# Attention shares scaled on ScalarE, and two steps reordered, in the opening of a four-layer kernel on 8 cores

## The edit

Three things are changed. ScalarE makes the shares, as a copy scaled by the reciprocal; VectorE keeps only the reciprocal, and the counts of the waits are set to that. `largest_weights(0)` on VectorE moves from ahead of the first diagonals to behind layer 0's block diagonals. On GpSimd `mixed_bias(0)` moves ahead of `split_low(1)`.

```diff
--- before.py
+++ after.py
@@ -230,8 +230,8 @@
         pool_const, ident_ok, blocks_ok, spread_ok, iota_ok, member_ok, pads_ok, same_ok, zero_ok = (
             sem(n) for n in ("pool_const", "ident_ok", "blocks_ok", "spread_ok", "iota_ok", "member_ok", "pads_ok",
                              "same_ok", "zero_ok"))
-        net_mm, net_act, att_dve, rep_mm = (
-            [sem(f"{n}{part}") for part in range(2)] for n in ("net_mm", "net_act", "att_dve", "rep_mm"))
+        net_mm, net_act, att_dve, rep_mm, shares_ok = (
+            [sem(f"{n}{part}") for part in range(2)] for n in ("net_mm", "net_act", "att_dve", "rep_mm", "shares_ok"))
         ctx_mm, ctx_ok, rep_ok, diag0_ok, diag_ok, mix_mm, bd_ok = (
             sem(n) for n in ("ctx_mm", "ctx_ok", "rep_ok", "diag0_ok", "diag_ok", "mix_mm", "bd_ok"))
         mb_ok, mb_hi_ok, mb_lo_ok = (sem(n) for n in ("mb_ok", "mb_hi", "mb_lo"))
@@ -535,9 +535,9 @@
                 m = TURNED[i]
                 if i == 0:
                     pool.wait_ge(in_mix[0], 32)
-                    pool.wait_ge(att_dve[0], 5)
+                    pool.wait_ge(att_dve[0], 4)
                 else:
-                    pool.wait_ge(att_dve[1], 7)
+                    pool.wait_ge(att_dve[1], 5)
                     pool.wait_ge(mb_hi_ok, i)
                     pool.wait_ge(mb_lo_ok, i)
                 g.tensor_tensor(bias_terms.rearrange("p (s o) -> p s o", s=SAMPLES),
@@ -582,8 +582,8 @@
 
             constants()
             split_low(0)
+            mixed_bias(0)
             split_low(1)
-            mixed_bias(0)
             split_low(2)
             split_low(3)
             diagonal(1)
@@ -686,6 +686,13 @@
                     s.activation(atte[:, m, :], attx[:, m, :], ACT.Exp,
                                  accum_out=atts[:, m:m + 1]).then_inc(net_act[part], 1)
 
+            def attention_shares(part):
+                act.wait_ge(zero_ok, 2)
+                act.wait_ge(att_dve[part], 2 + len(NETS[part]))
+                for m in NETS[part]:
+                    s.activation(shares[:, m, :, 0:EXPERTS], atte[:, m, None, :].broadcast_to((SAMPLES, 2, EXPERTS)),
+                                 ACT.Copy, scale=attr[:, m:m + 1]).then_inc(shares_ok[part], 1)
+
             def context_out():
                 act.wait_ge(ctx_mm, 1)
                 s.activation(conv_bias[:, :], bank["YB"][:, 0:SAMPLES], ACT.Copy).then_inc(ctx_ok, 1)
@@ -847,8 +854,10 @@
             networks_second_out(1)
             warm_exp()
             attention_exps(0)
+            attention_shares(0)
             split_high(1)
             attention_exps(1)
+            attention_shares(1)
             mixed_bias_high(0)
             split_high(2)
             split_high(3)
@@ -1097,16 +1106,11 @@
                     v.tensor_scalar(attx[:, m, :], lgs[:, m, :], attm[:, m:m + 1], None,
                                     ALU.subtract).then_inc(att_dve[part], 1)
 
-            def attention_shares(part):
+            def attention_sums(part):
                 n = len(NETS[part])
                 ms = slice(NETS[part][0], NETS[part][-1] + 1)
                 dve.wait_ge(net_act[part], 3 * n)
-                dve.wait_ge(zero_ok, 2)
                 v.reciprocal(attr[:, ms], atts[:, ms]).then_inc(att_dve[part], 1)
-                dve.wait_ge(att_dve[part], 2 + n)
-                for m in NETS[part]:
-                    v.tensor_scalar(shares[:, m, :, 0:EXPERTS], atte[:, m, None, :].broadcast_to((SAMPLES, 2, EXPERTS)),
-                                    attr[:, m:m + 1], None, ALU.mult).then_inc(att_dve[part], 1)
 
             def keep_attention(part):
                 a, b = NETS[part][0], NETS[part][-1] + 1
@@ -1343,17 +1347,17 @@
             zeros_and_ones()
             channel_mask()
             attention_less_largest(0)
-            attention_shares(0)
+            attention_sums(0)
             attention_less_largest(1)
             keep_attention(0)
-            largest_weights(0)
             first_diagonal(0)
             first_diagonal(1)
-            attention_shares(1)
+            attention_sums(1)
             mixed_bias_low(0)
             block_diagonals(0, 0)
             keep_attention(1)
             block_diagonals(0, 1)
+            largest_weights(0)
             weight_scales(0)
             keep_repeated()
             input_low(0, 0)
@@ -1616,7 +1620,7 @@
                 pe.wait_ge(ident_ok, 1)
                 freed(free)
                 for n, m in enumerate(NETS[part]):
-                    pe.wait_ge(att_dve[part], 3 + len(NETS[part]) + n)
+                    pe.wait_ge(shares_ok[part], n + 1)
                     tr(hb[0:BIASK, m * SAMPLES:(m + 1) * SAMPLES],
                        shares[:, m, :, :].rearrange("p a b -> p (a b)")[:, 0:BIASK],
                        ident[0:SAMPLES, 0:SAMPLES]).then_inc(net_mm[part], 1)
@@ -1835,7 +1839,7 @@
             attention_logits(1, free=(att_dve[0], 0, 2))
             turn_attention(0, free=None)
             warm_up(2)
-            repeat_attention(0, free=(att_dve[0], 0, 5))
+            repeat_attention(0, free=(att_dve[0], 0, 4))
             warm_up(2)
             mix_first(0, free=None)
             mix_first(1, free=None)
@@ -1843,7 +1847,7 @@
             turn_attention(1, free=(diag0_ok, 0, 2))
             warm_up(2)
             cond_turned(0, 0, free=(att_dve[1], 0, 3))
-            repeat_attention(1, free=(att_dve[1], 0, 7))
+            repeat_attention(1, free=(att_dve[1], 0, 5))
             context(free=(bd_ok, 0, 2))
             hidden_logits(0, 0, free=(rep_ok, 0, 2))
             cond_turned(0, 1, free=(c_lo_ok[0], 0))
```

## What the kernel has to compute

```python
def _L0_cond_ref(x, embedding, W0, b0, W1, b1, W2, b2, weight, bias_k):
    h = jax.nn.gelu(embedding @ W0 + b0, approximate=False)
    h = jax.nn.gelu(h @ W1 + b1, approximate=False)
    att = jax.nn.softmax((h @ W2 + b2) / T, axis=-1)            # (128 samples, 8 experts)
    agg_w = jnp.einsum('bk,koi->boi', att, weight[..., 0])      # a 32x32 kernel for each sample
    agg_b = att @ bias_k
    return jnp.einsum('boi,bih->boh', agg_w, x) + agg_b[:, :, None]
...
x = x + _L0_ffn_ref(_L0_cond_ref(x, cond_128, ...), ...)        # routed low-rank experts, top 2 of 8
x = x + _L1_ffn_ref(_L1_cond_ref(x, cond_128, ...), ...)        # grouped convolution, then the same
x = x + _L2_ffn_ref(_L2_cond_ref(x, cond_128, ...), ...)        # weights rounded to 8 bits: needs max |W| of each row
x = x + _L3_ffn_ref(_L3_cond_ref(x, cond_128, ...), ...)
```

## Baseline

| what | value |
|---|---|
| time, median of 3 runs | 156.38 us (155.44 to 156.65) |
| the profiled execution's own time | 156.64 us |
| its span, the slowest of 8 cores | 154.8 us |
| spans of cores 0 to 7 | 151.7, 153.5, 150.7, 154.8, 154.4, 154.8, 151.2, 154.8 us |
| mean granted TensorE clock of the cores | 0.998 to 1.000 |
| busy, core 7: PE, DVE, ACT, POOL | 138.4, 114.3, 101.7, 75.6 us |
| PE busy, core 7, from 8.00 to 17.30 us | 6.43 of 9.30 us |
| PE busy, core 7, from 17.30 to 154.85 us | 129.74 of 137.55 us |
| DMA share and rate, core 7, from 8.00 to 17.30 us | 0.95, 265 GB/s |

### One profiled run, no edit

One profiled execution on the slowest core, in us unless ns is written; L12 is line 12 of the kernel. 1 busy time (PEld: TensorE's weight loads), 2 busy tenths in 40 slices (PEclk: granted clock), 3 DMA queues, 4 the chain that ended last, 5 costly groups with the idle time before them and its releaser, 6 DMA issues.

```text
span 154.8 us, 2806 instructions; the slowest of 8 cores (150.7 to 154.8 us)
## 1 busy us (share of the span) xinstructions
PE 138.4 (89%) x809; PEld 100.0 (65%) x809; DVE 114.3 (74%) x402; ACT 101.7 (66%) x211; POOL 75.6 (49%) x85
## 2 busy tenths in 40 slices
PE   0587599999999999999996799987999999999991
PEld 0442559788888879877664476754575677668770
DVE  5012976789597969799988989698989969728461
ACT  3182403439989998788399788797986976841310
POOL 5035625481993745542133665454694474194300
PEclk9999999999999999999999999999999999999999
DMA  3999999903996500875787895576040055001023
GB/s 43 203 205 280 371 331 309 324 28 104 193 313 150 197 0 9 264 194 129 231 117 149 284 161 95 129 145 157 4 93 0 0 37 131 0 0 68 1 84 119
DMA packets 21553, 21.87 MB, mean 141 GB/s; under 512 B 11680, under 2 KB 14051, under 8 KB 21539
## 3 DMA queue, kind: packets, MB, share of 16 engines
q1 hardware_dynamic: 21539, 21.70, 55.4%
HBM read 18.11 MB, written 1.06 MB: 124 GB/s over the span
## 4 chain that ended last, share of the span: by engine, by line
PE 52%; DMA 14%; DVE 12%; ACT 9%; SPq 5%; issue 5%; POOL 1%; DVEq 0%; ACTq 0%; POOLq 0%
DMA wd<-whole 6%; PE X L1824 6%; DMA late<-in_wgu 5%; PE X L1679 4%; PE YA L315 4%; PE YA L316 3%; PE YA L317 3%; PE G L1786 3%; PE U L1786 3%; ACT wgu L718 3%; DMA late<-in_wd 3%; PE HB L1739 3%; DVE down_am L1063 2%; ACT whole L734 2%; PE YB L315 2%
## 5 line engine op out<-in xcount | busy, mean ns | idle before, releaser
L524 POOL TENSOR_TENSOR w_both<-wslot,w_both 128x648 fp32r<-128x648 f32 (+1 forms) x12 | 18.8, 1577 | 15.7 <-ACT w_both L704 15.6
L575 POOL TENSOR_TENSOR late<-gu 128x344 f32<-128x344 f32 x16 | 14.7, 921 | 14.2 <-ACT gu L818 10.4
L560 POOL TENSOR_TENSOR x<-x,bias 128x512 f32<-128x512 f32 x12 | 15.4, 1291 | 3.9 <-PE X L1679 3.9
L1786 PE MATMUL G<-wgu,q_t 128*128 128x344 bf16 x64 | 12.0, 309 | 2.4 <-DVE gu L1299 2.3
L1786 PE MATMUL U<-wgu,q_t 128*128 128x344 bf16 x64 | 12.0, 309 | 0.6 <-DVE gu L1312 0.6
L751 ACT ACTIVATE c_hi<-X 128x512 fp32r<-128x512 f32 x8 | 4.8, 598 | 11.3 <-PE X L1679 9.8
L315 PE MATMUL YA<-w_both,c_hi 128*128 128x512 f32 x24 | 11.2, 465 | 0.0
L315 PE MATMUL YB<-w_both,c_hi 128*128 128x512 f32 x24 | 11.1, 461 | 0.0
L1824 PE MATMUL X<-wd,q_t 128*128 128x512 bf16 (+1 forms) x44 | 10.8, 380 | 0.0
L818 ACT ACTIVATE gu<-gu,s 128x344 f32<-128x344 f32 x16 | 9.2, 577 | 2.2 <-DVE gu L1299 2.2
L704 ACT ACTIVATE w_both<-wslot 128x648 fp32r<-128x648 f32 (+1 forms) x12 | 8.7, 742 | 2.8 <-PE YA L317 1.7
(11 more groups left out here) (257 smaller groups left out, 412.8 us busy)
## 6 DMA issues: line engine op xcount, KB each, us to landing
wslot<-in_w SPq DMA_DIRECT2D x8, 324.0 KB, 7.1
late<-in_wgu SPq DMA_DIRECT2D x10, 256.0 KB, 7.9
wgu_s<-scales SPq DMA_DIRECT2D x4, 344.0 KB, 8.7
wslot<-in_w SPq DMA_DIRECT2D x4, 328.0 KB, 3.8
wgu_s<-in_wgu SPq DMA_DIRECT2D x5, 256.0 KB, 10.2
x<-in_x SPq DMA_DIRECT2D x4, 256.0 KB, 6.9
bias<-in_bias SPq DMA_DIRECT2D x3, 256.0 KB, 4.4
wslot<-in_b SPq DMA_DIRECT2D x3, 256.0 KB, 7.6
```

The lines of the kernel that those rows point to most:

```text
L524: g.tensor_tensor(lo, wslot[n % WSLOTS][:, 0:w], hi.bitcast(fp32), ALU.subtract).then_inc(w_lo_ok, 1)
L560: g.tensor_tensor(x[:, t, :], x[:, t, :], bias[l][:, :], ALU.add).then_inc(xb_ok[l], 1)
L575: g.tensor_tensor(hh[t % 2][:, c * ICH:(c + 1) * ICH], gu[:, c % 2, 1, :], gu[:, c % 2, 0, :], ALU.mult).then_inc(h_ok, 1)
L1786: last = mm(bank[b][:, 0:ICH], q_t[t % 2][:, k, :], wgu[:, k, at:at + ICH], start=(k == 0), stop=(k == KH - 1))
```

## Expected

From 17.3 us on TensorE's fixed list was taken to set the end (busy 129.7 of 137.6 us), its opening a chain; 156.4 us less 3.1 to 4 us, adjusted for later load waits, gave 152.9 us, range 151.4 to 155.0 us.

## Measured

Faster: a run takes 1.0% less time than it did.

| | before | after |
|---|---|---|
| time, median of 12 executions each | 156.3 us | 154.9 us |
| ratio, with its 95% interval | | 0.9898 (0.9865 to 0.9932) |
| the profiled execution's own time | 156.64 us | 156.14 us |
| its span, the slowest core | 154.8 us | 154.4 us |
| its spans, cores 0 to 7 | 151.7, 153.5, 150.7, 154.8, 154.4, 154.8, 151.2, 154.8 us | 150.4, 152.1, 153.0, 153.0, 151.1, 154.4, 152.3, 150.6 us |

The kernel is faster by 1.0%, about 1.5 us (1.4 us by the medians, 1.6 us by the ratio). 152.9 us was forecast, a gain of 3.5 us, so the measured time lies in the range, but less than half of the forecast gain came.

What follows compares the result with a forecast made beforehand.

Steps and rivals of the forecast that it cites:

- The cause: Core 7, opening: first diagonal stands behind group 0's row maxima, whose load lands at 15.8 us; VectorE idles 3.22 us.
- The shares on ScalarE: Opening: shares leave VectorE, cost ScalarE some 0.4 us, and with the mixed bias are done before the mixed kernels.
- The opening: Core 7: mixing can start near 14.2 us, 3.1 us earlier; first bias matmul near 18.5 instead of 21.63 us.
- core 2 as the measure of all cores: Whole span: a head start mostly carries; core 2's load landed 2.2 us earlier, its span is 4.1 us shorter.
- The rival named in the forecast: Opening: pieces 2 and 3 land late, postponed maxima hold later loads about 1 us; 157.3 us; slower given 0.04.

## Looking back

### Why the forecast had the right cause and twice the size

**The cause.** The first diagonal on VectorE stood behind the row maxima of weight group 0, which waited for a load that landed late. Moving these maxima behind the block diagonals, alone, made the kernel faster by 0.9% (ratio 0.991, 0.9866 to 0.9954); everything else of the change without that move gave 1.001 (0.9967 to 1.0055). That this wait was what held TensorE up was forecast, and it held: on core 7 VectorE had idled 3.22 us for the load, TensorE started mixing at 17.27 us and now does at 15.26 us, and the maxima run at 19.55 us in time that VectorE had spent waiting.

**The shares on ScalarE.** The forecast counted them as off the way once the maxima had moved. Those of the later networks were; those of layer 0 are not quite, as the next part shows. On core 7 VectorE's two small instructions for the later networks had taken 2.79 us while GpSimd split weights; ScalarE's take 0.51 us. With the maxima moved and the shares left on VectorE they ran ahead of that splitting, beside GpSimd's mixed bias, and took 0.53 us on five cores and 1.10 to 1.80 us on the three where they began earlier in GpSimd's work; on all eight they ended 0.03 to 0.17 us behind the mixed bias. The Trainium skill, SBUF — State Buffer, section "SBUF: two separate sides", says that GpSimd and a VectorE instruction in a two-port mode need the same pair of ports, that whichever starts first has it under an exclusive lock for its whole instruction, and that the other is blocked. The trace agrees: before, on core 7, VectorE's two ended at 20.36 us and GpSimd's two splitting ones at 20.34 us, and on core 2, with GpSimd idle, they took 0.36 us.

**The opening, mis-sized.** 3.1 us was forecast for the late cores, from core 7: mixing near 14.2 us and the first bias matmul near 18.5 us. They came at 15.26 and 19.11 us, the latter 2.5 us ahead of the 21.63 us before. Mixing was 1.06 us behind the forecast, and three things were not in its sum. In that execution the networks ended 0.7 us later than in the profile before, at steps that the change doesn't touch (the reciprocal of layer 0's sum at 12.12 instead of 11.41 us). The shares of layer 0, which ScalarE now makes, put 0.14 us on the way: from that reciprocal to TensorE's transposition of the shares it took 0.56 us and now takes 0.70 us. VectorE and TensorE of core 7, first before, then after:

```profile
11.41 0.15 DVE L1105 RECIPROCAL attr<-atts 16x1 f32<-16x1 f32 x1 [0.62 <-ACT atte L686]
11.97 0.18 PE L1620 MATMUL HB<-ident,conv_work 16*40 16x16 f32 x1
```

```profile
12.12 0.15 DVE L1113 RECIPROCAL attr<-atts 16x1 f32<-16x1 f32 x1 [0.62 <-ACT atte L686]
12.82 0.18 PE L1624 MATMUL HB<-ident,conv_work 16*40 16x16 f32 x1 [0.19 <-ACT conv_work L693]
```

And the warm-up matmuls had lain in idle time and now lie on the way. The chain that ended last, core 7 after (start us, us, what; L1562 are the warm-ups):

```profile
14.50 0.96 PE X L1562 x2
15.46 0.75 PE YA L1643 x4
16.21 1.39 PE YB L1643 x4
17.60 1.18 PE X L1562 x3
18.78 0.17 PE HB L1624 x2
```

The first two of them take 0.96 us ahead of the mixing. The diagonals, started at 14.54 us, would have let it begin at some 14.8 us (an estimate: before, it began 0.27 us after their start, 17.00 to 17.27 us), so the warm-ups hold it by some 0.45 us. From the mixing to the first bias matmul it then took 3.85 us instead of 4.36 us, which gave half a microsecond back.

**The step that failed: core 2 as the measure of all cores.** The forecast read the 4.1 us between the spans of core 7 and of core 2, whose load had landed early, as what the head start is worth, and took 3.1 to 4 us off the time of the whole chip. Three things were wrong with that. First, core 2 was one core in one execution: over 10 executions of the kernel before, the even cores needed 151.7 us and the odd ones 153.4 us, 1.7 us apart. The lateness is mostly that of the odd cores. Second, a head start was not carried to the end alike: with the change, 5 executions on the same chip gave 151.2 us for the odd and 151.4 us for the even cores, so the odd gained 2.2 us and the even 0.3 us, though both had come forward in the opening. Third, the time is that of the slowest of eight. Before, it was mostly one of the odd cores (7 of 10 executions), at 154.5 us; after, all eight are level and any of them can be it, at 152.9 us, still 1.6 us above the mean of the eight. From the one to the other is 1.6 us, and that is the measured gain.

**What was left of the head start.** Two profiles in which the row maxima stand ahead of the diagonals (the kernel before, and the full change with the maxima put back) are set against one of the full change. The odd cores then lead by 2.6 us at the second tile's first bias matmul (25.5 us to 22.9 us) and the even cores by 1.5 us (24.1 to 22.5 us); at the end it is 2.05 and 0.7 us. With a second profile of the full change in place of the first the odd cores lead by 3.5 us at the end and the even ones by 0.6 us, so it is the even cores that lose their lead each time. Of what is given back, 0.35 us is explained: with the share instructions gone from VectorE, an accumulator read of the routing at 25 us has 0.28 us of idle time ahead of it and TensorE waits 0.47 us for what follows. Three filler memsets and two waits put back in their place, and nothing else, took that away (13.64 us instead of 13.99 us for the stretch from the second to the third tile). The Trainium skill, Runtime: NRT & Kernel Launch, section "Instruction fetch mechanics", says that an engine's instructions come in blocks of 256, fetched while the previous ones run. No run here shows the block's edge itself, but that an idle time depends on the position in the stream alone agrees with it. With the filler the even cores needed 150.1 us (4 executions), 1.5 us less than before, so their lead need not be lost; why 0.35 us in the trace comes with more than 1 us in their spans stays open.

In the first profile the rest goes between the first gate matmul (77 us) and the third input turn (102 us), where the odd cores' lead falls from 2.8 to 2.0 us and the even cores' from 1.2 to 0.7 us. In that stretch single cores lose much at once. Core 5 after: ScalarE waits for transposing transfers of the down weights,

```profile
90.22 0.63 ACT L741 ACTIVATE whole<-wslot 128x512 bf16<-128x512 f32 x1 [2.78 <-DMA wd<-whole]
...
95.15 0.63 ACT L741 ACTIVATE whole<-late 128x512 bf16<-128x512 f32 x1 [1.54 <-DMA wd<-whole]
```

TensorE idles 2.16 us for ScalarE, and then its granted clock is 0.50, the lower of its two levels (1.2 GHz), from 97.6 to 99.7 us; the same four matmuls that take 0.75 us elsewhere take 1.37 us:

```profile
96.32 0.77 PE L1743 MATMUL HB<-w_both,c_hi 128*128 128x272 f32 x4 [2.16 <-ACT c_hi L755]
...
97.64 1.37 PE L1790 MATMUL U<-wgu,q_t 128*128 128x344 bf16 x4
```

```profile
core 5: us, PE busy (x) PEld busy (x) DVE busy (x) ACT busy (x) POOL busy (x), PEclk, DMA share, GB/s
...
97.60:99.70 2.10, 2.10 (x8) 1.18 (x8) 2.00 (x10) 2.10 (x3) 1.89 (x2) 0.50 0.69 146
99.70:101.00 1.30, 1.30 (x4) 0.72 (x3) 0.24 (x1) 0.68 (x2) 0.54 (x1) 0.56 0.97 203
```

Core 5 ended as the slowest, at 154.4 us against 150.6 us on core 7. Its mean granted clock over the whole span is 0.989, by this stretch; in the 13 counted executions of the full change the slowest core was one with 0.989 four times, and the six cores with it had spans of 153.0 us on the mean, the others of 151.1 us. But the transposing is not what takes back the lead: with plain transfers in its place, which leave the down weights unturned, the kernels before and after took 154.69 and 153.57 us, only 1.1 us apart. What takes the even cores' lead in that stretch stays open.

**The rival named in the forecast**, that weight pieces 2 and 3 land too late for a gain, didn't come: on core 7 ScalarE split both without waiting. On cores 0, 1 and 5 it waited 0.34 to 1.10 us for the last of them, and their first bias matmuls, at 18.13 to 19.05 us, were no later than core 7's.

### What to carry to other kernels

An instruction that waits for a load should not stand, on an in-order engine, ahead of work that others wait for: moving this one wait off the way was worth 1%, and the two other parts together nothing that could be measured. Before a lead seen on one core is taken for the gain, look at the same rows on all cores and in several executions: here the late half came forward by 2.6 us in the opening and gained 2.2 us, the other half by 1.5 us and gained 0.3 us, and the slowest core, by which the time goes, gained 1.6 us. Work that is only there to fill idle time, as the warm-ups here, must be counted anew when the idle time goes.

### What the runs showed of the hardware

- Odd cores got the load of weight group 0 later than even ones. In the full change with the maxima put back ahead of the diagonals, the maxima of group 0, which wait for it, started at 15.1 to 15.6 us on the four odd cores and at 14.1 to 14.7 us on the four even ones; before, at 15.2 to 17.6 us and at 13.4 to 14.1 us, but for core 4, at 15.7 us. The Trainium skill, HBM Reference, section "Specifications (TRN2)", says that two cores form a domain and share the bandwidth of its memory. In these runs one of the two came off worse; that they pair as even and odd, no run shows.
- Taking three small instructions and their waits out of VectorE's stream brought an idle time of 0.28 to 0.30 us ahead of the first tile's accumulator read, on every core of the four profiles without them, and on none of the four with them or the filler. On 31 of those 32 cores TensorE waited for it.
- The 12 transposing transfers cost about 2%: with plain ones of the same bytes, which leave the down weights unturned, the kernel before went from 157.85 to 154.69 us.
